# Two matmuls on zeros ahead of each tile of the relation passes of a four-layer graph network

### What does this kernel compute?

```python
N_ENT = 3125                       # nodes, 128 features, float32
def _rgcn_layer(x, W, SW, b, src, dst, rel):
    xt = jnp.einsum('nd,rde->rne', x, W)       # 8 relations
    msg = xt[rel, src]                         # 103125 edges
    agg = jax.ops.segment_sum(msg, dst, num_segments=x.shape[0])
    return jax.nn.relu(agg + x @ SW + b)
x = _rgcn_layer(entity_emb, w1, sl1, b1, src, dst, edge_type)
x = _rgcn_layer(x, w2, sl2, b2, src, dst, edge_type)
```

### What was edited?

In `add_tiles`, before TensorE waits for the gathered rows of a tile, it runs two float16 matmuls of 512 columns, with a 128x128 block of zeros as weights and zeros as the moving data. They accumulate into the last PSUM bank and so add zero to it. Both passes run it, 806 tiles each.

```diff
+BESIDE = 2
...
                     for k in range(U):
                         t = i * U + k
+                        for n in range(BESIDE):
+                            nc.tensor.matmul(pb[BANKS - 1][:, :], zeros[:, 0:P], zeros[:, :], start=False, stop=False)
                         nc.tensor.wait_ge(slot_sem(t), got0[slot_sem(t)] + 16 * (t // (2 * U) + 1))
                         nc.tensor.matmul(sums[:, bass.ds(place[k], P)], slot(t), round_hots(i)[:, k, :],
                                          start=False, stop=False).then_inc(summed_n, 1)
```

### What does the profiler show before the change?

One profiled execution on the slowest core, in us unless ns is written; L12 is line 12 of the kernel. 1 busy time (PEld: TensorE's weight loads), 2 busy tenths in 40 slices (PEclk: granted clock), 3 DMA queues, 4 the chain that ended last, 5 costly groups with the idle time before them and its releaser, 6 DMA issues.

```text
span 4245.6 us, 42582 instructions
## 1 busy us (share of the span) xinstructions
PE 3018.8 (71%) x12281; PEld 1976.1 (47%) x12281; DVE 1981.4 (47%) x4125; ACT 704.3 (17%) x1923; POOL 2360.7 (56%) x2466
## 2 busy tenths in 40 slices
PE   5666798996888888887276666666667666666666
PEld 3454444554666666565243434434434433334334
DVE  7666585557988888898631111111122111111112
ACT  2334201002444434344210000000001000000000
POOL 3000000005777777776237777777775777777776
PEclk8888898997999999899675555555557555555555
DMA  3545754554445454544042222222223222222222
GB/s 126 219 196 215 288 233 192 212 221 111 116 113 118 111 116 112 110 119 95 3 152 53 53 52 53 53 53 53 53 76 136 53 52 53 53 53 53 52 53 64
DMA packets 236739, 456.13 MB, mean 107 GB/s; under 512 B 64036, under 2 KB 183570, under 8 KB 231392
## 3 DMA queue, kind: packets, MB, share of 16 engines
q1 hardware_dynamic: 158728, 291.44, 19.3%
q0 software_dynamic: 77792, 161.98, 15.9%
HBM read 336.68 MB, written 116.51 MB: 107 GB/s over the span
## 4 chain that ended last, share of the span: by engine, by line
PE 31%; DMA 29%; POOL 17%; issue 13%; DVE 7%; ACT 1%; SPq 1%; ACTq 0%; DVEq 0%; POOLq 0%
DMA edge_buffers<-rel_table,relidx 27%; POOL round_buffers L1131 12%; PE sums L801 9%; PE sums L604 9%; POOL edge_buffers L576 5%; PE sums L712 3%; PE sums L707 2%; PE sums L1589 2%; PE sums L719 1%; PE sums L1175 1%; DVE logits L1330 1%; PE sums L1253 1%; DVE positive L1327 1%; PE sums L1178 1%; DVE round_buffers L1358 1%
## 5 line engine op out<-in xcount | busy, mean ns | idle before, releaser
L576 POOL DMA_INDIRECT edge_buffers<-rel_table,relidx x1612 | 1529.2, 949 | 585.3 <-PE sums L604 434.0
L604 PE MATMUL sums<-edge_buffers 128*128 128x128 f32 x3224 | 1250.9, 494 | 748.3 <-DMA edge_buffers<-rel_table,relidx 744.2
L604 PEld LDWEIGHTS sums<-edge_buffers 128*128 128x128 f32 x3224 | 800.7, 310 | 1201.6 <-issue 1200.8
L587 DVE TENSOR_SCALAR edge_buffers<-iota,rel 128x128 f32<-128x128 f32 x1612 | 332.8, 298 | 1641.2 <-PE sums L604 1641.2
L1131 POOL DMA_INDIRECT round_buffers<-xs_t,srcs x806 | 766.6, 951 | 571.4 <-DMA xd_t<-round_buffers 326.0
L633 ACT ACTIVATE trio<-sums,c_L_b 128x256 f32<-128x256 f32 (+1 forms) x16 | 8.0, 500 | 2014.7 <-PE sums L608 2014.7
L951 POOL IOTA trio<- 128x806 int32 x1 | 0.8, 806 | 589.6 <-ACT H L519 589.6
L1175 PE MATMUL sums<-round_buffers,ident 128*128 128x408 f32 x620 | 277.5, 531 | 25.6 <-DMA round_buffers<-xs_t,srcs 20.8
L1178 PEld LDWEIGHTS sums<-round_buffers 128*128 128x128 f32 x1612 | 242.7, 197 | 75.4 <-issue 64.9
L1275 ACT ACTIVATE trio<-sums 128x128 f32 x806 | 223.7, 278 | 280.9 <-PE sums L1253 208.0
L1253 PE MATMUL sums<-round_buffers 128*128 128x128 f32 x1612 | 245.4, 304 | 3.5 <-DVE round_buffers L1336 2.0
(11 more groups left out here) (290 smaller groups left out, 2954.7 us busy)
## 6 DMA issues: line engine op xcount, KB each, us to landing
chunk_and_window<-adj SPq DMA_DIRECT2D x10, 5600.0 KB, 16.0
round_buffers<-xd_t SPq DMA_DIRECT2D x806, 68.0 KB
adj_chunk<-adj SPq DMA_DIRECT2D x9, 5600.0 KB, 16.5
adj<-adj_window SPq DMA_DIRECT2D x11, 3850.0 KB, 11.2
adj<-chunk_and_window SPq DMA_DIRECT2D x10, 3850.0 KB, 10.6
edge_buffers<-rel_table,relidx POOLq DMA_INDIRECT x1612, 2.5
rel_table<-table_stages SPq DMA_DIRECT2D x50, 512.0 KB, 2.6
round_buffers<-xs_t,srcs POOLq DMA_INDIRECT x806
```

Of the source, the lines that this page charges most:

```text
L576: nc.gpsimd.indirect_dma_start(slot(t), None, table[:, :], bass.IndirectOffsetOnAxis(ap=index[:, t:t + 1], axis=0)).then_inc(slot_sem(t), 16)
L587: made = nc.vector.tensor_scalar(round_hots(i)[:, k, :], iota[:, :], rel[:, t:t + 1], None, ALU.is_equal)
L604: nc.tensor.matmul(sums[:, bass.ds(place[k], P)], slot(t), round_hots(i)[:, k, :], start=False, stop=False).then_inc(summed_n, 1)
```

### How fast was the old version?

| | |
|---|---|
| median of 3 runs | 4248.3 us |
| the profiled execution | 4247.63 us |
| its span in the trace | 4245.6 us |
| TensorE busy | 3018.8 us (71%) |
| GpSimd busy | 2360.7 us (56%) |
| VectorE busy | 1981.4 us (47%) |
| ScalarE busy | 704.3 us (17%) |
| the chain that ended last | TensorE 31%, DMA 29%, GpSimd 17%, issue 13%, VectorE 7% |

### What was expected?

The prediction took gather issue to pace the steady part, with the close of the first pass on the path: 4248.3 + 7.9 - 1.6 - 1.0 = 4253.6 us. It predicted 4253 us, 4244 to 4268 in 8 of 10 cases.

### Did it help?

New time over old: 1.0012, so close to no change.

| | before | after |
|---|---|---|
| median of 32 runs | 4248.38 us | 4253.31 us |
| the profiled execution | 4247.63 us | 4258.54 us |
| its span in the trace | 4245.6 us | 4257.2 us |
| TensorE busy | 3018.8 us | 3209.0 us |
| GpSimd busy | 2360.7 us | 2367.4 us |

The ratio is 1.0012, with a 95% interval of 1.0006 to 1.0017: the kernel is 4.9 us slower by the medians. The profiled execution lies above all 32 timed ones (4249.0 to 4257.33 us), so its trace is read stretch by stretch and not by its span.

A forecast was written before the change was run, and what follows sets the result against it.

The forecast's parts named there:

- The gathers set the pace of the steady part: Steady part of the passes: GpSimd issues a gather every 1.25 us, TensorE's sums are no real wait, so time stays.
- The clock: Steady part: pairs at 1.2 GHz make a tile 1.65 us, TensorE runs without a gap, clock reaches 1.00 within 7 us.
- way to a clearly slower kernel: Both passes: zeros don't raise the clock, TensorE paces at 1.65 us a tile, 645 us more, about 4893 us.
- 26 buffers: Steady part: if the clock falls back now and then, the 26 buffered tiles absorb it.
- Price of a pair: Close of the first pass: two zero matmuls per tile, 18 pairs at 0.44 us, add 7.9 us.
- What the clock gives back: A clock already up saves 1.6 us at the first tables, roughly 1 us at both passes' last tile and transposes.
- The rival: Every gather, raised after the result: TensorE's extra work slows each by some 3.5 ns; no chance given.

### Why was the prediction right?

**What sets the time.** The main cause of the slower kernel is the close of the first pass: there TensorE works almost without a gap through 18 tiles and the second tables, which the second pass waits for, and the matmuls on zeros, a pair per tile, add 0.43 us a pair to that. With the pairs on these 18 tiles alone, the kernel took 7.6 us more than before; with the pairs on all other tiles and none on these, it took 3.5 us less, which is not clear of noise. With all of them it is 4.9 us slower (when measured again beside those two, 3.3 us, ratio 1.0009, 0.9999 to 1.0018).

**The gathers set the pace of the steady part: shown.** The prediction said that a gather costs GpSimd 1.25 us and that its gap is no wait for TensorE. TensorE's load of a tile was raised from two matmuls to four, 657 us busy of 700, and GpSimd issued 559 gathers as before. At six, a tile cost 1.52 us, and the kernel took 4690 us. The limit thus lies between the 1.08 us from start to start that a tile takes with four, where TensorE has no gap, and 1.52 us. The 425 us that six cost over four are close to what a limit of 1.25 us gives: 1612 x (1.52 - 1.25) = 435 us.

**The clock: right in outcome, and the way there seen only in short falls.** The granted clock went from 0.50 to 0.99 in the steady part. TensorE had been busy 62% of it at 1.2 GHz, with gaps of a few tenths of a microsecond for each tile; with the pairs it was busy 72% at 2.4 GHz, with gaps about as short. The prediction had the pairs begin at 1.2 GHz and fill TensorE until the clock rose; in fact the clock stood at 1.00 when the pass began, as it had before the change, where it then fell to 0.50 within 6 us of the first gather. With the pairs it fell seven times in that trace, each time for a moment, and rose again. One of these falls, on TensorE:

```profile
3345.64 0.58 PE L607 MATMUL sums<-edge_buffers 128*128 128x128 f32 x2 [1.45 <-DMA edge_buffers<-rel_table,relidx]
3346.01 1.06 PE L605 MATMUL sums<-zeros 128*128 128x512 f16 x2
3346.86 0.63 PE L607 MATMUL sums<-edge_buffers 128*128 128x128 f32 x2
3347.29 1.06 PE L605 MATMUL sums<-zeros 128*128 128x512 f16 x2
3348.14 0.63 PE L607 MATMUL sums<-edge_buffers 128*128 128x128 f32 x2
...
3349.59 0.59 PE L605 MATMUL sums<-zeros 128*128 128x512 f16 x2
3350.02 0.38 PE L607 MATMUL sums<-edge_buffers 128*128 128x128 f32 x2
```

At 0.50, TensorE had no gap, as the prediction had it, and the clock came back. But a tile then took 3348.14 - 3346.86 = 1.28 us, not 1.65 us. The prediction had counted 0.78 us for the tile's own matmuls, which is what they show when each tile waits for its rows; with work right behind them they took 0.43 us. So its way to a clearly slower kernel was priced far too high: had the clock stayed at 0.50, an estimate from these rows is 1612 x (1.28 - 1.25) = 48 us, about 4300 us, and not 4893 us. The falls (a mean of 0.91 over 20 us) left the gathers alone, as expected of 26 buffers.

**Price of a pair: right; 18 of them cost less than 18 prices.** Forecast 0.44 us from eight such matmuls in the trace before; measured 0.43 us from start to start. The Trainium skill ("TensorE: Matmul & The Clock Gate", section "Wait — 56ns, not 53.3ns?") gives 215.7 ns from start to start for back-to-back matmuls of 512 columns at 2.4 GHz. The traces here agree: 0.43 us for two. The prediction added 18 x 0.44 = 7.9 us. The traces show 6.8 us: the 18 tiles stand in six groups of three between the table matmuls, and in one of these groups TensorE had stood idle for 0.67 us before the change, and with the pairs this idle time is gone, so 0.9 us of the pairs' time cost nothing. Two further matmuls on each of the 18 tiles, with no such gap left to fill, cost 7.8 us.

**What the clock gives back: mis-sized.** The prediction took 1.6 us at the first tables, 6.97 - 5.40 us, and 1 us at the last tile and transposes of the passes, 2.6 us in all. Against the kernel before, the traces show 1.4 us: 0.2 us at the first tables, 0.5 us between the gather of the tile ahead of them and their start, and 0.7 us in the tail of the second pass, where the pairs also cost something (two further matmuls per tile lengthened it by 1.0 us). The first tables could not shrink to 5.40 us. From the start of the first table matmul, TensorE at 2.4 GHz finished its first two after 1.1 us and then stood 0.73 us for VectorE's fold of the next bank, a wait that the slow clock had hidden; and the second and third groups of tables took 5.78 us even before the change, at a clock of 1.00. So the first group took 6.6 us until the next matmul instead of 6.8 us. The closing stretch without pairs says the same: the wait between the passes was only 0.6 us shorter than before. The rest of that kernel's 3.5 us is the tail's 0.7 us and what the runs' spread leaves open.

**The number was in part luck.** By the traces the balance is 6.8 - 1.4 = 5.4 us, by the prediction 7.9 - 2.6 = 5.3 us; the medians say 4.9 us. The pairs were put 1.1 us too high and what the clock gives back 1.2 us too high, and the two errors cancel.

**The rival.** The first trace of the changed kernel had gathers slower by 3.5 ns each, which adds up to 5.6 us, as large as the effect itself. It was not the change: in the changed kernel run again the gathers were back within 1.4 ns of the kernel before, and in the slow trace the gathers of an earlier stage, which the change doesn't touch, were slower in the same measure (with intervals over 1.3 us left out, 2.6 ns in either).

### What carries over to other kernels?

Work put in front of a wait is free only while the engine's load per step stays below the pace that another engine sets, here 1.25 us: four extra matmuls per tile cost 12.5 us in all, six cost 438 us. Look for the stretches where that engine has no gap, such as the drain between two passes, and leave the filler out there: that kept the faster clock at no measurable cost, though the gain of 3.5 us (ratio 0.9993, 0.9984 to 1.0002) was not clear of noise. When adding up what work costs in a full engine, take times from start to start with the next instruction right behind: the busy time of an instruction that stands alone (0.78 us for a tile) can be nearly twice that (0.43 us). And a clock that doubles saves nothing on an engine that waits for somebody else; compare two traces stretch by stretch, since a difference of 3.5 ns in a repeated instruction can belong to the execution and not to the change.

### What did the runs show of the hardware?

In the first relation pass before the change TensorE was never idle for more than 1.7 us at a time and yet stood at a granted clock of 0.50 for 974 of its 1009 us (2186 to 3160 us); with the pairs the clock was 0.99 in the steady part, although the added matmuls had zeros for both operands and changed no sum. Whether other operands would do the same no run here shows. The granted clock says nothing of useful work: the kernel with the clock up was the slower one.

An indirect gather of 128 rows of 512 bytes cost GpSimd 0.94 us and a gap of 0.30 us wherever it waited for nothing, with TensorE at 0.50 or at 0.99. Leaving out intervals over 1.3 us, gathers started every 1.248 to 1.249 us in six of the seven traces and every 1.251 us in one, from one execution to another of the same code.
